# Queries and keys in two fp32r parts, two heads in TensorE's two row halves, and row maxima of two heads at once

## The chip, the core and the metric

The program runs on one NeuronCore of a Trainium2 chip. That core has five engines that run side by side and wait for each other through semaphores: TensorE (PE for its matmuls, PEld for its weight loads), VectorE (DVE), ScalarE (ACT), GpSimd (POOL), and SyncE (SP), which here only issues DMAs. The metric is the device time of one execution in microseconds.

## The reference

Two transformer layers on x of shape (4, 512, 512), in float32:

```python
x = x + attn0(layernorm(x))        # 32 heads of 16, softmax over all 512 keys
x = x + ffn0(layernorm(x))         # one 512x512 product with dequantized weights
x = x + attn1(layernorm(x))        # rotary q and k, causal mask, 32 heads of 16
x = x + ffn1(layernorm(x))         # three 512x512 products with +-1 weights, relu between

# the attention of both layers
scores = einsum('bqhd,bkhd->bhqk', q, k) * hd ** -0.5
probs  = softmax(scores)           # layer 1: scores above the diagonal are -1e30 first
ctx    = einsum('bhqk,bkhd->bqhd', probs, v)
```

## The kernel before

There are six stages, one after the other: projections of layer 0 (`pre_phase`), its attention, its output and feed-forward products (`post0_phase`), and the same three for layer 1. Between two stages all engines meet.

**Projections.** Each of 16 token tiles (128 tokens) is normalized, transposed and multiplied by the three weight matrices. Queries and keys are then transposed so that the 16 numbers of a head lie on partitions, and are split into three bf16 parts that add up to the float32 value. ScalarE copies the high part, VectorE subtracts, ScalarE copies the middle part, VectorE subtracts again (`split`, lines 257 to 261 and 348 to 351). The parts go to DRAM (L228) in `parts_dram`.

**Attention.** A *group* is one batch and eight heads; there are 16 groups in a layer. A group has two *quads* of four heads, and its work is laid out in eight *steps*. Step s works on quad s // 4 and on key tile k = s % 4. In it TensorE does three kinds of product:

- *Score tiles* (`score_tile`, L809) of the **next** group: queries on the rows, keys on the columns, only to find the maximum of each row. One step does the four query tiles of one head. The six pairs of parts (`Q_BLOCKS`, `K_BLOCKS`) are stacked on 96 partitions. VectorE reduces each tile to its row maxima (L738). In layer 1 a product of the identity with a mask (L812) adds the causal mask to the last 128 columns.
- *Shifted tiles* (`shifted_tile`, L820), four in a step, one for each head h: keys on the rows, queries on the columns, from the same 96 rows and three more that subtract the row maximum. ScalarE takes the exponential of each into `probs` (L786); I call these e0 to e3. They use two PSUM banks in turn in layer 0 and three in layer 1, so ST h waits for an exponential two or three back.
- The *weighting* (`weigh`, L836) of the step **before**: the values of four heads, in four column quarters of the array, times `probs` of all four heads, in float32 (eight matmul instructions). It adds up over the four key tiles of a quad in one bank.

In layer 1 GpSimd first sets the probabilities above the diagonal to zero (L710, behind a small gate instruction L707), and the weighting waits for that (`masked`). In steps 1 and 5 ScalarE copies out the finished weighting of a quad (`copy_out`, L776) right behind e0, and the weighting that starts the next quad waits for this copy (`o_copied`).

The maxima go to GpSimd (split into parts, L685 to L694), TensorE (transpose, L845), ScalarE (copy, L772) and by DMA (`place_max`, L641) into the last rows of `q_rows`. SP loads the parts of later groups with twelve DMAs for a quad (L635). The order on every engine is the order of the code: no scheduler moves anything. A stage begins with the score tiles of its first group, which nothing else accompanies.

## Time and profile before

| | |
|---|---|
| time, median of 3 runs | 1399.73 us (1398.68 to 1400.63) |
| span of the profiled execution | 1394.1 us |
| PE busy | 1301.7 us, 93% |
| DVE busy | 935.4 us, 67% |
| ACT busy | 771.6 us, 55% |
| POOL busy | 333.1 us, 24% |

The profile comes from one execution. The span is the time from its first to its last instruction, and the runs' times lie 5.6 us above it, which is what surrounds the span. A matmul's row shows its duration up to its end in PSUM. Matmuls overlap, so the distance between two starts, and not the duration, is what one costs in a row of them. A row "x4" in a timeline merges four instructions and runs from the start of the first to the end of the last.

### The profile page before, as it was taken

How to read it: one execution, taken by the hardware profiler on the slowest of the kernel's cores; microseconds unless marked ns; L12 is line 12 of the kernel's file. 1: busy time of each engine (PE TensorE's matmuls, PEld its weight loads, DVE VectorE, ACT ScalarE, POOL GpSimd, SP SyncE). 2: the span in 40 equal slices, each digit the busy share in tenths (PEclk: the TensorE clock that was granted, in tenths of full speed). 3: DMA queues.
4: the chain of work that ended last, by engine and by line, in shares of the span. 5: the costliest groups of instructions: out<-in, count | busy, mean ns of one | idle time of the engine just before them, and what ended most of it. 6: DMA issues, size and time to landing. Idle time of an engine off the chain costs nothing. (4 is left out here: it accounts for less than half of the span.)

```text
span 1394.1 us, 27684 instructions
## 1 busy us (share of the span) xinstructions
PE 1301.7 (93%) x7872; PEld 756.3 (54%) x7872; DVE 935.4 (67%) x1716; ACT 771.6 (55%) x1571; POOL 333.1 (24%) x739
## 2 busy tenths in 40 slices
PE   7999879999999999979989999569999999989997
PEld 5888612333333333258868888334555555457885
DVE  6767567788888888447656666546777777555553
ACT  4333317777777777732125555146777777734443
POOL 0000046411111111134330000356444444400000
PEclk9999959999999999999999999789999999999999
DMA  5433382222222222031102233642223223111101
GB/s 192 137 91 85 93 175 78 64 69 69 65 60 61 68 69 69 16 91 46 60 1 63 74 90 91 132 104 67 79 87 87 79 86 89 41 45 55 48 29 51
DMA packets 141926, 106.52 MB, mean 76 GB/s; under 512 B 16176, under 2 KB 133296, under 8 KB 141872
## 3 DMA queue, kind: packets, MB, share of 16 engines
q1 hardware_dynamic: 140592, 101.65, 26.3%
q0 software_dynamic: 1280, 4.20, 0.8%
q8 instruction: 28, 0.46, 0.1%
q14 instruction: 26, 0.21, 0.1%
HBM read 67.25 MB, written 29.36 MB: 69 GB/s over the span
## 5 line engine op out<-in xcount | busy, mean ns | idle before, releaser
L738 DVE TENSOR_REDUCE att_row_max<-att_s 128x2 f32<-128x1024 f32 (+4 forms) x768 | 514.5, 727 | 148.6 <-PE att_s L812 76.9
L786 ACT ACTIVATE att_probs<-att_st 128x512 f32<-128x512 f32 (+3 forms) x1024 | 488.7, 519 | 186.7 <-PE att_st L820 175.2
L820 PE MATMUL att_st<-att_q_rows,att_k_rows 99*128 99x512 bf16 (+3 forms) x1024 | 342.3, 347 | 12.7 <-DMA att_q_rows<-att_max_rows 6.9
L809 PE MATMUL att_s<-att_k_rows,att_q_rows 96*128 96x512 bf16 (+3 forms) x1024 | 304.4, 356 | 26.6 <-DMA att_k_rows<-qk_parts 23.5
L836 PE MATMUL att_o<-att_probs,att_v_group 128*32 128x512 f32 (+3 forms) x2048 | 233.2, 527 | 6.5 <-POOL att_probs L710 4.4
L820 PEld LDWEIGHTS att_st<-att_q_rows,att_k_rows 99*128 99x128 bf16 x1024 | 94.3, 98 | 257.6 <-ACT att_probs L786 199.2
L809 PEld LDWEIGHTS att_s<-att_k_rows,att_q_rows 96*128 96x128 bf16 x1024 | 101.0, 100 | 93.5 <-issue 28.0
L812 PE MATMUL att_s<-att_maskb,att_identb 128*128 128x128 bf16 x512 | 116.0, 227 | 0.0
L674 POOL MEMSET att_v_group<- 128x1024 f32 x4 | 3.7, 952 | 350.5 <-issue 350.5
L685 POOL TENSOR_TENSOR att_max_parts<-att_row_max,att_zeros 128x16 bf16<-128x16 f32 x64 | 14.1, 220 | 291.0 <-DVE att_row_max L738 290.9
L710 POOL TENSOR_SCALAR_AFFINE_SELECT att_probs<-att_probs 128x512 f32<-128x512 f32 x128 | 81.2, 634 | 0.0
L836 PEld LDWEIGHTS att_o<-att_probs,att_v_group 128*32 128x32 f32 x2048 | 40.6, 108 | 74.0 <-issue 61.6
L351 DVE TENSOR_TENSOR pre_parts<-pre_rest,pre_parts 128x512 bf16<-128x512 f32 x64 | 44.3, 692 | 44.6 <-ACT pre_parts L261 44.6
L261 ACT ACTIVATE pre_parts<-pre_rest 128x512 bf16<-128x512 f32 x64 | 40.4, 631 | 58.5 <-DVE pre_rest L348 58.5
L772 ACT ACTIVATE att_max_rows<-att_t 12x512 bf16<-12x512 bf16 x64 | 36.5, 570 | 48.2 <-PE att_t L845 48.2
L812 PEld LDWEIGHTS att_s<-att_maskb,att_identb 128*128 128x128 bf16 x512 | 52.2, 102 | 17.1 <-issue 1.8
L744 DVE RECIPROCAL att_sums<-att_t 128x16 f32<-128x16 f32 x64 | 16.5, 257 | 64.4 <-PE att_t L854 64.4
L707 POOL TENSOR_TENSOR att_gate<-att_zeros 128x1 f32<-128x1 f32 x128 | 24.7, 193 | 145.4 <-ACT att_probs L786 145.0
L105 PE MATMUL pre_q<-qkv_w_hi,pre_xT_hi 128*128 128x512 f32 x128 | 55.2, 431 | 4.1 <-DVE qkv_w_lo L378 2.7
L1382 PE MATMUL post_h<-post_act_hi,post1w_signs 128*128 128x512 f32 x128 | 51.4, 402 | 2.2 <-DVE post_act_lo L930 2.2
L105 PE MATMUL pre_k<-qkv_w_hi,pre_xT_hi 128*128 128x512 f32 x128 | 53.1, 415 | 0.0
L107 PE MATMUL pre_q<-qkv_w_hi,pre_xT_lo 128*128 128x512 f32 x128 | 52.5, 410 | 0.0
(143 smaller groups left out, 2171.6 us busy)
## 6 DMA issues: line engine op xcount, KB each, us to landing
qk_parts<-pre_parts SPq DMA_DIRECT2D x96, 256.0 KB, 2.7
att_q_rows<-qk_parts SPq DMA_DIRECT2D x360, 64.0 KB, 2.3
att_k_rows<-qk_parts SPq DMA_DIRECT2D x360, 64.0 KB, 2.3
main_x<-in_L_attn_x SPq DMA_DIRECT2D x16, 256.0 KB, 2.6
post0w_a_tile<-main_heads SPq DMA_DIRECT2D x16, 256.0 KB, 2.6
post1w_a_tile<-main_heads SPq DMA_DIRECT2D x16, 256.0 KB, 2.7
out<-main_x POOLq DMA_DIRECT2D x16, 256.0 KB, 2.3
pre_w_raw<-in_L_attn_attn_qkvw SPq DMA_DIRECT2D x3, 1024.0 KB, 6.2
```

The lines of the kernel that those rows point to most:

```text
L105: pe.matmul(out, lhs_hi, rhs_hi, start=first, stop=False)
L107: return pe.matmul(out, lhs_lo, rhs_hi, start=False, stop=last)
L261: act.activation(parts[:, pair, n, 1, :, at:at + P], rest[:, n, :].rearrange("p (g t) -> p g t", g=KT), ACT.Copy)\
L351: dve.tensor_tensor(parts[:, pair, n, 2, :, at:at + P], piece, parts[:, pair, n, 1, :, at:at + P], ALU.subtract).then_inc(l_done[n], 1)
L710: pool.affine_select(diagonal, diagonal, [[0, QH], [1, P]], ALU.is_ge, 0.0, base=0, channel_multiplier=-1).then_inc(masked, 1)
L738: dve.reduce_max(row_max[:, quad, qt:qt + SPAN, h:h + 1], src, AX_X)\
L786: act.activation(probs[:, s % 2, h, q0:T], st_use(s, h)[0][:, q0:T], ACT.Exp, scale=SCALE)\
L809: mm = pe.matmul(s_bank[qt], q_rows[0:QK_ROWS, buf, h, qt * P:(qt + 1) * P], k_rows[0:QK_ROWS, buf, h, 0:n], start=True, stop=not causal)
L812: mm = pe.matmul(s_bank[qt][:, n - P:n], identb[:, :], maskb[:, :], start=False, stop=True)
L820: mm = pe.matmul(bank[:, q0:T], k_rows[0:MAX_ROWS, buf, h, k * P:(k + 1) * P], q_rows[0:MAX_ROWS, buf, h, q0:T], start=True, stop=True)
L836: mm = pe.matmul(o_bank[32 * h:32 * h + 32, q0:T], v_group[:, par, k, s // QT * QH + h, :], probs[:, s % 2, h, q0:T], start=(k == 0), stop ...
L1382: pe.matmul(h_bank[o % 2][:, :], w, act_hi[:, n, k, :], start=(k == 0), stop=False)
```

## The change

- Queries and keys are split into two fp32r parts instead of three bf16 ones. Three pairs of parts are stacked, which takes 48 partitions, and 50 with the rows for the maxima.
- Even heads lie on partitions 0 to 63, odd heads on 64 to 127, so a score tile or shifted tile uses one row half of TensorE's array. Score tiles of an odd and an even head follow each other.
- A step now does two query tiles of two heads (`Q_ORDER`), and one reduction takes the maxima of both heads. The causal mask is added by two 64-row products for each score tile (L786 of the changed kernel) instead of one 128-row product.
- The order in a step is now ST0, two score tiles, ST1, weighting, ST2, two score tiles, ST3. Both layers have two banks for the shifted tiles.
- The parts are float32 in DRAM. SP waits for all parts before it loads the first, and fills the rows of -1 with 16 small DMAs that GpSimd's memsets filled before. The loops over groups are written out.
- The maxima are split into two parts, so GpSimd does two operations for four and two DMAs place them instead of three.

```diff
-PARTS = 3
+PARTS = 2
-Q_BLOCKS = (0, 1, 2, 0, 1, 0)
-K_BLOCKS = (0, 0, 0, 1, 1, 2)
+Q_BLOCKS = (0, 0, 1)
+K_BLOCKS = (0, 1, 0)
+HALF = 64
...
                     act.activation(parts[:, pair, n, 0, :, at:at + P],
                                    qkT_bank[n][:, :].rearrange("p (g t) -> p g t", g=KT), ACT.Copy)\
                        .then_inc(h_done[n], 1)
-                    act.wait_ge(r_done[n], j + 1)
-                    act.activation(parts[:, pair, n, 1, :, at:at + P],
-                                   rest[:, n, :].rearrange("p (g t) -> p g t", g=KT), ACT.Copy)\
-                       .then_inc(m_done[n], 1)
...
-                load(0, 0, 0)
-                load(0, 0, 1)
-                load(1, 1, 0, quads=2)
                 for pair in range(2):
-                    sp.wait_ge(parts_out[pair], B * 96)
-                place_max(0, 0, 0)
+                    sp.wait_ge(parts_out[pair], B * PART_OUTS)
+                load(0, 0)
+                load(0, 1)
+                sp.wait_ge(ones_set, 3)
+                for odd in range(2):
+                    at = HALF * odd + QK_ROWS
+                    for buf in range(4):
+                        for pair in range(QH // 2):
+                            sp.dma_start(k_rows[at:at + PARTS, buf, pair, :].bitcast(F32), minus[:, :])\
+                              .then_inc(minus_in, 16)
+                load(1, 0)
+                load(1, 1)
+                place_max(0, 0)
...
+                def pair_max(t, s):
+                    quad, first = s // QT, s % QT // 2 * 2
+                    for i, qt in enumerate(Q_ORDER[s % 2]):
+                        n = (qt + 1) * P if causal else T
+                        at = 2 * (STEPS * t + s) + i
+                        dve.wait_ge(s_tile, 2 * at + 2)
+                        dve.reduce_max(row_max[:, quad, qt, first:first + 2], s_banks[:, 2 * i:2 * i + 2, 0:n], AX_X)\
+                           .then_inc(s_max, 1)
...
+                def score_tile(t, s, i, odd):
+                    buf, pair, qt = 2 * (t % 2) + s // QT, s % QT // 2, Q_ORDER[s % 2][i]
                     n = (qt + 1) * P if causal else T
+                    at, bank = HALF * odd, 2 * i + odd
+                    wait(pe, s_max, 2 * (STEPS * t + s) + i - 1)
+                    mm = pe.matmul(s_banks[:, bank, 0:n], q_rows[at:at + QK_ROWS, buf, pair, qt * P:(qt + 1) * P],
+                                   k_rows[at:at + QK_ROWS, buf, pair, 0:n], start=True, stop=not causal)
                     if causal:
+                        for j in range(2):
+                            mm = pe.matmul(s_banks[:, bank, n - P:n], halves[at:at + HALF, j, 0, :],
+                                           halves[at:at + HALF, j, 1, :], start=False, stop=j == 1)
                     mm.then_inc(s_tile, 1)
...
+                    buf, at = 2 * (t % 2) + s // QT, HALF * (h % 2)
+                    wait(pe, exp_done, 4 * STEPS * t + 4 * s + h - 1)
+                    mm = pe.matmul(st_bank[h % 2][:, q0:T], k_rows[at:at + MAX_ROWS, buf, h // 2, k * P:(k + 1) * P],
+                                   q_rows[at:at + MAX_ROWS, buf, h // 2, q0:T], start=True, stop=True)
...
-                        shifted_tile(t, s, buf, 3 if causal else 2)
-                        if s > 0:
-                            weigh(t, par, s - 1)
-                        elif not first:
-                            weigh(t - 1, 1 - par, STEPS - 1)
-                        if not causal:
-                            shifted_tile(t, s, buf, 3)
+                        for i in range(2):
+                            shifted_tile(t, s, 2 * i)
+                            if not last:
+                                score_tile(t + 1, s, i, 1)
+                                score_tile(t + 1, s, i, 0)
+                            shifted_tile(t, s, 2 * i + 1)
+                            if i == 0:
+                                weigh_before(t, s)
```

TensorE, attention of layer 0, one step of the first group before. `att_st` is a shifted tile, `att_s` a score tile, `att_o` the weighting of the step before.

```order
L820 MATMUL att_st<-att_q_rows,att_k_rows 128x512 [waits att0_exp_done] x2
L809 MATMUL att_s<-att_k_rows,att_q_rows 128x512 [waits att0_s_max] x3
L820 MATMUL att_st<-att_q_rows,att_k_rows 128x512 [waits att0_exp_done]
L809 MATMUL att_s<-att_k_rows,att_q_rows 128x512 [waits att0_s_max]
L820 MATMUL att_st<-att_q_rows,att_k_rows 128x512 [waits att0_exp_done]
L836 MATMUL att_o<-att_probs,att_v_group 32x512 [waits att0_exp_done]
```

The same place in the changed kernel:

```order
L795 MATMUL att_st<-att_q_rows,att_k_rows 128x512 [waits att0_exp_done]
L782 MATMUL att_s<-att_k_rows,att_q_rows 128x512 [waits att0_s_max] x2
L795 MATMUL att_st<-att_q_rows,att_k_rows 128x512 [waits att0_exp_done] x2
L782 MATMUL att_s<-att_k_rows,att_q_rows 128x512 [waits att0_s_max] x2
L795 MATMUL att_st<-att_q_rows,att_k_rows 128x512 [waits att0_exp_done]
L811 MATMUL att_o<-att_probs,att_v_group 32x512 [waits att0_exp_done]
```

Each piece ends with a weighting. The "x2" of the second piece is ST3 of one step and ST0 of the next. Before, ST0, ST1 and ST2 of a step stand ahead of the weighting and ST3 behind it; now ST0 and ST1 stand ahead, ST2 and ST3 behind.

TensorE, attention of layer 1, the first group, from one weighting to the next, before:

```order
L820 MATMUL att_st<-att_q_rows,att_k_rows 128x256 [waits att1_exp_done]
L809 MATMUL att_s_2<-att_k_rows,att_q_rows 128x128 [waits att1_s_max]
L812 MATMUL att_s_2<-att_maskb,att_identb 128x128
L809 MATMUL att_s_2<-att_k_rows,att_q_rows 128x384 [waits att1_s_max]
L812 MATMUL att_s_2<-att_maskb,att_identb 128x128
L820 MATMUL att_st<-att_q_rows,att_k_rows 128x256 [waits att1_exp_done]
L809 MATMUL att_s<-att_k_rows,att_q_rows 128x256 [waits att1_s_max]
L812 MATMUL att_s<-att_maskb,att_identb 128x128
L820 MATMUL att_st<-att_q_rows,att_k_rows 128x256 [waits att1_exp_done]
L809 MATMUL att_s<-att_k_rows,att_q_rows 128x512 [waits att1_s_max]
L812 MATMUL att_s<-att_maskb,att_identb 128x128
L820 MATMUL att_st<-att_q_rows,att_k_rows 128x256 [waits att1_exp_done]
L836 MATMUL att_o<-att_probs,att_v_group 32x384 [waits att1_masked]
```

The same step (key tile 2, 256 columns) in the changed kernel:

```order
L795 MATMUL att_st<-att_q_rows,att_k_rows 128x256 [waits att1_exp_done]
L782 MATMUL att_s<-att_k_rows,att_q_rows 128x512 [waits att1_s_max]
L786 MATMUL att_s<-att_halves 128x128 x2
L782 MATMUL att_s<-att_k_rows,att_q_rows 128x512 [waits att1_s_max]
L786 MATMUL att_s<-att_halves 128x128 x2
L795 MATMUL att_st<-att_q_rows,att_k_rows 128x256 [waits att1_exp_done]
L811 MATMUL att_o<-att_probs,att_v_group 32x384 [waits att1_masked]
L811 MATMUL att_o<-att_probs,att_v_group 32x384 x3
L795 MATMUL att_st<-att_q_rows,att_k_rows 128x256 [waits att1_exp_done]
L782 MATMUL att_s<-att_k_rows,att_q_rows 128x128 [waits att1_s_max]
L786 MATMUL att_s<-att_halves 128x128 x2
```

Before, the weighting stands behind all four shifted tiles of the step; now it stands behind two of them, and the third and fourth come after it.

SP at the start of the attention of layer 0, before and then in the changed kernel (`att_minus` holds the -1 that fill the last rows of the keys):

```order
L635 DMA att_q_rows<-qk_parts 16x4x512 x6
L635 DMA att_k_rows<-qk_parts 16x4x512 x6
L635 DMA att_q_rows<-qk_parts 16x4x512 x6
L635 DMA att_k_rows<-qk_parts 16x4x512 x6
L635 DMA att_q_rows<-qk_parts 16x8x512 x6
L635 DMA att_k_rows<-qk_parts 16x8x512 x6
L641 DMA att_q_rows<-att_max_rows 1x4x512 x3
```

```order
L597 DMA att_q_rows<-qk_parts 16x2x512 x6
L597 DMA att_k_rows<-qk_parts 16x2x512 x6
L597 DMA att_q_rows<-qk_parts 16x2x512 x6
L597 DMA att_k_rows<-qk_parts 16x2x512 x6
L627 DMA att_k_rows<-att_minus 2x512 x16
L597 DMA att_q_rows<-qk_parts 16x2x512 x6
L597 DMA att_k_rows<-qk_parts 16x2x512 x6
L597 DMA att_q_rows<-qk_parts 16x2x512 x6
L597 DMA att_k_rows<-qk_parts 16x2x512 x6
L604 DMA att_q_rows<-att_max_rows 2x2x512 x2
```

Ahead of the first placing of maxima stand 36 DMAs before and 64 now.

## Rows read from the trace of the kernel before

**Rows 1.** The page, part 1: busy us of each engine, share of the span, instructions.

```profile
PE 1301.7 (93%) x7872; PEld 756.3 (54%) x7872; DVE 935.4 (67%) x1716; ACT 771.6 (55%) x1571; POOL 333.1 (24%) x739
```

**Rows 2.** Busy time by stretch, then granted clock, DMA share, GB/s; steady attention, both layers.

```profile
352.70:550.90 198.20, 197.74 (x1154) 63.10 (x1153) 160.52 (x161) 155.27 (x289) 31.93 (x104) 1.00 0.22 65
1037.10:1208.00 170.90, 168.57 (x1589) 90.10 (x1586) 130.15 (x326) 128.37 (x324) 80.17 (x253) 1.00 0.27 80
```

**Rows 3.** Timeline, layer 0: start us, duration us, engine, line, operation, count.

```profile
300.91 0.38 PE L820 MATMUL att_st<-att_q_rows,att_k_rows 99*128 99x512 bf16 x1
...
301.13 0.38 PE L809 MATMUL att_s<-att_k_rows,att_q_rows 96*128 96x512 bf16 x1
...
301.33 1.08 ACT L786 ACTIVATE att_probs<-att_st 128x512 f32<-128x512 f32 x2 [0.27 <-PE att_st L820]
301.35 0.38 PE L820 MATMUL att_st<-att_q_rows,att_k_rows 99*128 99x512 bf16 x1
...
301.66 1.07 PE L836 MATMUL att_o<-att_probs,att_v_group 128*32 128x512 f32 x8
...
302.66 0.61 PE L820 MATMUL att_st<-att_q_rows,att_k_rows 99*128 99x512 bf16 x2
...
303.09 0.60 ACT L786 ACTIVATE att_probs<-att_st 128x512 f32<-128x512 f32 x1 [0.67 <-PE att_st L820]
```

**Rows 4.** Timeline, layer 1, around 1100 us.

```profile
1099.65 1.50 ACT L786 ACTIVATE att_probs<-att_st 128x256 f32<-128x256 f32 x4
...
1100.67 0.85 PE L836 MATMUL att_o<-att_probs,att_v_group 128*32 128x384 f32 x8
1101.24 0.19 POOL L707 TENSOR_TENSOR att_gate<-att_zeros 128x1 f32<-128x1 f32 x1 [1.13 <-ACT att_probs L786]
1101.38 0.63 POOL L710 TENSOR_SCALAR_AFFINE_SELECT att_probs<-att_probs 128x512 f32<-128x512 f32 x1
...
1103.06 0.64 PE L836 MATMUL att_o<-att_probs,att_v_group 128*32 128x256 f32 x8
...
1103.63 0.39 PE L820 MATMUL att_st<-att_q_rows,att_k_rows 99*128 99x512 bf16 x1
```

**Rows 5.** Groups of instructions, 960 to 1200 us (layer 1), shapes apart.

```profile
L786 ACT ACTIVATE att_probs<-att_st 128x512 f32<-128x512 f32 x102 | 54.5, 598 | 15.9 <-PE att_st L820 15.9
...
L812 PEld LDWEIGHTS att_s<-att_maskb,att_identb 128*128 128x128 bf16 x404 | 39.6, 98 | 13.4
...
L786 ACT ACTIVATE att_probs<-att_st 128x128 f32<-128x128 f32 x101 | 26.8, 277 | 30.7 <-PE att_st L820 26.1
...
L820 PE MATMUL att_st<-att_q_rows,att_k_rows 99*128 99x128 bf16 x100 | 22.0, 220 | 0.0
```

**Rows 6.** Timeline and then line 1382 alone: fp32r products of 512 columns.

```profile
1364.36 0.50 PE L1382 MATMUL post_h<-post_act_hi,post1w_signs 128*128 128x512 f32 x1 [1.41 <-DVE post_act_lo L930]
1364.70 0.39 PE L1383 MATMUL post_h<-post_act_lo,post1w_signs 128*128 128x512 f32 x1
1364.93 0.39 PE L1382 MATMUL post_h<-post_act_hi,post1w_signs 128*128 128x512 f32 x1
...
L1382 PEld LDWEIGHTS post_h<-post_act_hi,post1w_signs x128: 186/188/192, 1252.4 to 1379.7; 128*128 128x128 f32 x128
```

**Rows 7.** SP's timeline, start of layer 0's attention.

```profile
171.56 0.73 SPq L228 DMA_DIRECT2D qk_parts<-pre_parts  x1
172.96 2.92 SPq L635 DMA_DIRECT2D att_q_rows<-qk_parts  x6
...
196.59 2.04 SPq L641 DMA_DIRECT2D att_q_rows<-att_max_rows  x3
```

**Rows 8.** DMA issues, 155 to 205 us: count, KB each, median us to landing.

```profile
qk_parts<-pre_parts SPq DMA_DIRECT2D x9, 256.0 KB, 3.0
```

**Rows 9.** Busy time by stretch: the starts of both attention stages.

```profile
171.00:209.00 38.00, 24.31 (x59) 4.98 (x63) 23.63 (x22) 5.71 (x9) 16.64 (x20) 0.51 0.85 184
...
882.00:946.00 64.00, 41.67 (x279) 20.04 (x280) 31.46 (x76) 21.32 (x47) 34.65 (x62) 0.71 0.53 113
```

More of the change, by code:

```diff
@@ L596, in attention_phase, with rows_in @@
         sums_done, ctx_done = m.sem("sums_done"), m.sem("ctx_done")
[L597 to L608 removed]
+        QK_DMAS = 4 * len(Q_BLOCKS)
+        Q_ORDER = ((3, 0), (2, 1))
+        def rows_in(t):
+            return 16 * QK_DMAS * (t // 2 + 1)
         post.stage(m)
```

306 lines of the change are left out of this document (130 added, 176 removed).

## The prediction

> **What bounds the kernel now.** I first read the page's busy times: TensorE is busy for 1301.7 of 1394.1 us and no other engine comes near [rows 1]. Then I read the busy time of the two attention stages alone, in windows that hold whole groups. The first window of [rows 2] has eight groups of layer 0 (ACT's 289 instructions are 256 exponentials, 8 x 4 copies and one more), so a step takes 198.2 / 64 = 3.10 us. The second has nine groups of layer 1 (324 = 288 + 36), so a step takes 170.9 / 72 = 2.37 us. TensorE is busy for 99.8% and 98.6% of them, at a granted clock of 1.00 (2.4 GHz). DVE needs 160.5 / 64 = 2.51 us a step in layer 0, and ACT 155.3 / 64 = 2.43 us. So TensorE is the bound, and the reader may expect that less work for it is less time. The third view, the timeline, speaks against this. In layer 0 a weighting starts 0.31 us after the shifted tile ahead of it and the next shifted tile starts 1.00 us after the weighting [rows 3]. In that stretch TensorE can feed nothing to ACT, which idles 0.67 us for the tile behind it. What matters is therefore where in the step the weighting stands, and the change moves it.
>
> **TensorE's work.** In layer 0 two score or shifted tiles next to each other now use different row halves. If they run side by side, eight tiles at 0.22 us (the distance of starts at 300.91 and 301.13, [rows 3]) become four pairs. No row shows two row halves at work. The nearest one is the weighting, whose eight instructions in four column quarters take 1.00 us, where eight in sequence would take at least 8 x 0.22 = 1.76 us, so quarters do run side by side; I take it that halves do too. A pair still needs two weight loads. An fp32r load shows 188 ns against 98 for bf16 [rows 5, 6]. What one costs where nothing hides it is seen in the first product after a stop: its successor starts 0.34 us after it, where the later distance is 0.23 us [rows 6], so 0.11 us. Two loads are then 0.22 us, as long as one product of 512 columns. In layer 0 the eight tiles fall from 8 x 0.22 = 1.76 to 8 x 0.11 = 0.88 us, and TensorE's work by 0.88 us a step. In layer 1 it is eight loads at 0.11 and eight mask products at about 0.05, or 1.3 us, where before four tiles of each kind at an average of 320 columns and four masks took about 1.3 us too; there is nothing to gain. The bounds of a load: not under 0 (hidden wholly), not over 0.19 us (its full duration, if loads don't overlap).
>
> The Trainium skill ("TensorE: Matmul & The Clock Gate", Weight-path perf modes) says that the fast weight load serves 128 bf16 weights but never float32. The two durations above agree, and by this rule fp32r tiles pay for each load where they are short or stand behind a wait.
>
> **The loop in layer 0.** ST(h) now always waits for the exponential two back, and ST2 and ST3 stand behind the weighting. I follow a step from the end of e3 of the step before to the end of its own e3: hand-over 0.05 (estimate from the 0.04 us between a shifted tile's end at 301.29 and e at 301.33), weight load of ST1 0.11, ST1 to weighting 0.31, weighting to ST2 1.00, load of ST2 0.11, ST2's duration and hand-over 0.38 + 0.04, then e2 and e3 back to back 1.08 [rows 3]. The sum is 3.08 us. It holds whatever TensorE has saved, since the score tiles lie in the shadow of the exponentials. In two of eight steps the weighting also waits for ACT's copy of the finished quad, which comes behind e0: e0 starts 0.10 after e3's end, the copy 0.48 later and takes 0.59 (as long as an exponential), so the weighting starts at about 1.22 where it would start at 0.47. That is 0.75 x 2 / 8 = 0.19 us a step. Together 3.27 us against 3.10: **0.17 x 120 steps = 20 us slower** (the first and last group are left out). Without any visible weight load it is 3.05 us, 6 us faster; with loads of 0.19 us it is 3.43 us, 40 us slower.
>
> **The loop in layer 1.** Here the weighting also waits for GpSimd, which waits for e3. Before, four shifted tiles of the next step stood between them; now two do. From the end of e3: to the gate 0.09 (ACT ends at 1101.15, the gate starts at 1101.24), gate 0.14, select 0.63 [rows 4], hand-over 0.05, weighting to ST2: 1.00 at 512 columns, 0.57 at 256 (1103.06 to 1103.63), so a mean of about 0.68 over the four sizes, load of ST2 0.11, its duration 0.30 (between 0.38 and 0.22 [rows 3, 5]) and hand-over 0.04, then e2's start to e3's start, and e3 0.44 (mean of 598 and 277 ns [rows 5]). e3 follows e2 after 0.33 us if ST3 is ready. Between ST2 and ST3 lie two score tiles and four masks, that is three fp32r loads and four bf16 ones, 3 x 0.11 + 4 x 0.05 = 0.53. The sum is 2.81 with 0.33 and 3.01 with 0.53; I take 2.95, nearer the second, since rows show loads in order. Against 2.37 that is 0.58 us a step, over 14 groups of 8 steps **65 us slower**. The first two groups have GpSimd's weight preparation in their way already; I add 3 us for them. The bounds per step: 2.70 without visible loads (0.11 less), 3.2 with loads of 0.19 us: 37 to 93 us.
>
> **The starts of the attention stages.** SP issued its first load at 172.96, right after the last store of parts, and placed the first maxima from 196.59 on [rows 7]. Twelve loads took 5.95 us, or 0.49 each. Now SP waits until all parts have landed: a store lands 3.0 us after its issue [rows 8]. The shorter split ends earlier and the stores of 512 KB for 256 take longer; I take 2.5 us. Ahead of the maxima stand 48 loads at 0.49, and 16 tiny DMAs at 0.5 to 0.68 (the second is a maxima DMA's, 2.04 / 3). That puts the placing at 175.5 + 23.5 + 8 to 11 = 207 to 210, 10 to 13 us later, where it was not waiting for SP before. I take **10 us for each layer, 20 together**, between 4 (if SP issues these faster) and 28. TensorE is at 1.2 GHz here anyway (0.51 and 0.71 granted on the mean of these stretches, [rows 9]).
>
> **At nothing** I cost these. The projections lose one ACT and one DVE operation of three-operation splits, but TensorE is their bound. Maxima in two parts shorten GpSimd's chain, which is a step ahead of its reader. One reduction for two heads is the same in layer 0 (two of 1024 elements a step) and saves DVE a little in layer 1, where it has slack. The written-out loops could cost instruction fetch; steady groups show none. If the covers of the last fail, it is a few us.
>
> The Trainium skill ("TensorEngine Tiling (Array Packing)", Key Properties) says that a change of the tiling mode drains TensorE. The trace agrees: 0.31 us from shifted tile to weighting against 0.22 between like tiles [rows 3]. The count of such changes per step stays at two; only the transposes add some, in TensorE's new slack. By the rule nothing more than that is due.
>
> **Sum.** 1394.1 + 20 + 65 + 3 + 20 = 1502.1 us of span. The median of the runs lies 5.6 us above the span, so **1507 us**.
>
> **Rivals.**
> (a) *The row halves don't run side by side*, since their loads or outputs collide. For it: no row shows it. Against it: column quarters do. Then two score tiles more stand between ST0 and ST1 and between ST2 and ST3, about 0.3 us a step in layer 0 (36 us) and 0.2 in layer 1 (22 us): 1565 us. Chance 0.14.
> (b) *TensorE stays what decides, and its relief reaches the end.* For it: 99.8% busy now. The step would fall to DVE's 2.51 us in layer 0 (-71 us), and in layer 1 to a TensorE of about 2.2 us (-19 us), with the starts +20: 1394.1 - 70 + 5.6 = 1330 us. It decides from the point at which the way from e3 over the weighting to the next e3 takes less than 2.5 us in layer 0; by the rows it would have to lose 0.6 us of 3.1, most of the weighting's 1.00. Chance 0.05. That the two balance within 0.2% (2.8 us, about what a measurement of this kernel tells from no change) needs layer 1's loop at half its price and all loads free: 0.02.
> (c) *The granted clock falls in layer 1.* TensorE now stands still 1 us or so in each step, with half the array in use. For it: in the stretch from 882 to 946 us, with pauses, the clock was 0.71 [rows 9]. Against it: TensorE still works over half of each step. At 1.2 GHz the weighting, ST2 and what is up to ST3 double, about 1.2 us a step: over 112 steps 135 us more, 1640 us. Chance 0.07.
> (d) The forecast: both loops close through the weighting. Chance 0.72; its own range is 1455 to 1545.
>
> The range takes (a) in and leaves (b) and (c) out: 1450 to 1572. Slower by over 0.2%: (a), (c), (d), 0.93. Same 0.02, faster 0.05.
>
> **What would show it.** A group of layer 0 should last about 26 us and of layer 1 about 23.6, TensorE's busy share should fall well below 90% there, with its idle time ahead of the weighting put down to GpSimd's select in layer 1, and ACT's idle time ahead of e2 put down to ST2. ST pairs should start within some 0.1 us of the score tile beside them. The first exponential should come 10 us later in each layer. I am wrong if the steps fall below 3.0 and 2.5 us, or if odd and even tiles start 0.2 us apart at 512 columns (a).

## The result

The changed kernel takes **1605.45 us** (median; 1594.13 to 1621.65) against 1400.18 us beside it: 1.144 times as long, 95% interval 1.137 to 1.151. The forecast was slower, to 1507 us and at most 1572. The direction was right and the size was not: of 205 us the forecast had half. The profile is of the longest of the four runs (1621.65 us); the runs differ in how long the clock stayed at half, with a mean granted clock of 0.844 in this one and 0.871 in the shortest. A part of the page (busy time and share of each engine; then the span in 40 slices, with TensorE's busy tenths and its granted clock in tenths) says why:

```profile
PE 1430.8 (88%) x8384; PEld 870.5 (54%) x8384; DVE 893.9 (55%) x1400; ACT 735.1 (45%) x1507; POOL 291.5 (18%) x605
...
PE   7999568888888888898999849999999988879997
...
PEclk9999669999999997899999955555555599959999
```

From slice 25 to slice 32 TensorE is busy nine tenths of the time, and its clock is at five tenths. That is layer 1's attention. The stretches, with busy time, then granted clock, DMA share and GB/s at the end, answer to [rows 2] and [rows 9]; the first is eight groups of layer 0's steady part, the second and third are five groups of layer 1 each, then come the start of layer 0's attention with the first 21 us of its first group, its last group, and layer 1's long stretch at half clock:

```profile
323.70:534.20 210.50, 183.20 (x1154) 70.76 (x1155) 163.55 (x161) 152.08 (x289) 25.04 (x72) 1.00 0.23 62
1068.30:1238.10 169.80, 164.93 (x1042) 91.59 (x1041) 72.85 (x101) 76.23 (x181) 39.95 (x120) 0.50 0.18 48
1304.60:1420.10 115.50, 97.28 (x1041) 55.66 (x1041) 71.86 (x101) 71.62 (x181) 39.97 (x120) 1.00 0.23 64
...
172.00:234.00 62.00, 33.39 (x113) 12.15 (x114) 30.28 (x29) 12.36 (x22) 16.85 (x21) 0.51 0.47 137
613.00:646.00 33.00, 28.50 (x108) 9.08 (x108) 2.08 (x5) 18.18 (x35) 1.68 (x3) 0.64 0.06 17
...
975.00:1302.00 327.00, 314.69 (x2010) 174.37 (x2007) 139.94 (x191) 147.20 (x349) 96.76 (x253) 0.51 0.18 48
```

The first holds eight groups (256 + 32 + 1 instructions of ACT), so a group of layer 0 takes 210.5 / 8 = 26.3 us for 24.8 before. In layer 1 the same five groups' worth of instructions (181 of ACT, 1041 products) takes 169.8 us at half clock and 115.5 us at the full clock: 34.0 and 23.1 us a group for 19.0 before.

The profiled execution (span 1619.9 us, 225.8 more than before) divides like this. Its first exponential of layer 0 comes 11.3 us later (213.3 for 202.0), layer 0 from there to the start of its last one takes 433.0 for 397.5 us (+35.5), the way to layer 1's first 322.9 for 311.1 (+11.8), layer 1 480.0 for 313.5 (+166.5), and the rest is equal (+0.7). Layer 0's 35.5 are 1.5 x 14 = 21 from steady groups, 5 from the first group and 9 from the last, both of which ran partly at half clock (the rows from 172 and from 613 us). Layer 1's 166.5 would be about 4.1 x 16 = 66 at the full clock; 100 are the clock (its last group too ran mostly at half clock, 29.0 us for 16.0).

The timeline of a step of layer 0 answers to [rows 3] (start, duration, engine, line, operation):

```profile
350.33 0.50 PE L795 MATMUL att_st<-att_q_rows,att_k_rows 50*128 50x512 f32 x1
350.77 1.06 PE L811 MATMUL att_o<-att_probs,att_v_group 128*32 128x512 f32 x8
351.76 0.50 PE L795 MATMUL att_st<-att_q_rows,att_k_rows 50*128 50x512 f32 x1
351.76 0.73 PE L782 MATMUL att_s<-att_k_rows,att_q_rows 48*128 48x512 f32 x2
352.11 0.40 PE L795 MATMUL att_st<-att_q_rows,att_k_rows 50*128 50x512 f32 x1
...
350.44 1.09 ACT L757 ACTIVATE att_probs<-att_st 128x512 f32<-128x512 f32 x2 [0.16 <-PE att_st L795]
352.30 1.09 ACT L757 ACTIVATE att_probs<-att_st 128x512 f32<-128x512 f32 x2 [0.77 <-PE att_st L795]
```

ST2 and the odd head's score tile start together at 351.76, in two row halves, and the next pair starts 0.35 us later, about the 0.11 for a weight load that nothing hides and 0.23 [rows 6]. ACT does e0 and e1 at 350.44, then waits 0.77 us for the ST2 that stands behind the weighting, and does e2 and e3 at 352.30.

In layer 1 the two waits stand where the prediction put them. In the five groups at the full clock, 40 steps, ACT waits for a shifted tile and TensorE's weighting for GpSimd's selection (us in total, times, longest):

```profile
ACT att_probs L757 <- PE att_st L795: 41.6, 60, 1.1
PEld att_o L811 <- POOL att_probs L671: 13.8, 30, 0.6
```

SP's timeline of the start answers to [rows 7]:

```profile
176.05 2.69 SPq L597 DMA_DIRECT2D att_q_rows<-qk_parts  x6
...
188.69 9.90 SPq L627 DMA_DIRECT2D att_k_rows<-att_minus  x16
...
209.81 1.32 SPq L604 DMA_DIRECT2D att_q_rows<-att_max_rows  x2
```

### The profile page after: what moved, and what is told of

Read it like the earlier page. It is cut to its first block and busy times, and to the rows that moved or that the text cites. A ratio compares the mean times of both kernels' runs of the same rounds, so it can differ in the third digit from the quotient of the medians.

```text
span 1619.9 us, 23370 instructions
## 1 busy us (share of the span) xinstructions
PE 1430.8 (88%) x8384; PEld 870.5 (54%) x8384; DVE 893.9 (55%) x1400; ACT 735.1 (45%) x1507; POOL 291.5 (18%) x605
## 5 line engine op out<-in xcount | busy, mean ns | idle before, releaser
L706 DVE TENSOR_REDUCE att_row_max<-att_s 128x2 f32<-128x1024 f32 (+3 forms) x512 | 520.0, 1023 | 351.5 <-PE att_s L786 240.1
L795 PE MATMUL att_st<-att_q_rows,att_k_rows 50*128 50x512 f32 (+3 forms) x1024 | 473.4, 518 | 61.4 <-ACT att_probs L757 40.0
L795 PEld LDWEIGHTS att_st<-att_q_rows,att_k_rows 50*128 50x128 f32 x1024 | 220.4, 228 | 379.5 <-ACT att_probs L757 217.5
L782 PE MATMUL att_s<-att_k_rows,att_q_rows 48*128 48x512 f32 (+3 forms) x1024 | 387.9, 487 | 35.9 <-DMA att_k_rows<-qk_parts 26.1
L811 PE MATMUL att_o<-att_probs,att_v_group 128*32 128x512 f32 (+3 forms) x2048 | 285.9, 638 | 51.2 <-ACT att_o_rows L748 34.2
L782 PEld LDWEIGHTS att_s<-att_k_rows,att_q_rows 48*128 48x128 f32 x1024 | 181.3, 231 | 45.7 <-issue 29.1
L786 PE MATMUL att_s<-att_halves 64*128 64x128 bf16 x1024 | 155.7, 286 | 0.0
L786 PEld LDWEIGHTS att_s<-att_halves 64*128 64x128 bf16 x1024 | 74.4, 127 | 8.9 <-issue 2.3
L830 PE MATMUL att_t<-main_const,att_o_rows 128*128 128x128 f32 x256 | 53.0, 341 | 1.4 <-ACT att_o_rows L748 1.4
L110 PE MATMUL pre_q<-qkv_w_lo,pre_xT_hi 128*128 128x512 f32 x128 | 52.1, 407 | 0.0
```

The source lines that it names most:

```text
L110: pe.matmul(out, lhs_hi, rhs_lo, start=False, stop=False)
L706: dve.reduce_max(row_max[:, quad, qt, first:first + 2], s_banks[:, 2 * i:2 * i + 2, 0:n], AX_X)\
L782: mm = pe.matmul(s_banks[:, bank, 0:n], q_rows[at:at + QK_ROWS, buf, pair, qt * P:(qt + 1) * P], k_rows[at:at + QK_ROWS, buf, pair, 0:n], ...
L786: mm = pe.matmul(s_banks[:, bank, n - P:n], halves[at:at + HALF, j, 0, :], halves[at:at + HALF, j, 1, :], start=False, stop=j == 1)
L795: mm = pe.matmul(st_bank[h % 2][:, q0:T], k_rows[at:at + MAX_ROWS, buf, h // 2, k * P:(k + 1) * P], q_rows[at:at + MAX_ROWS, buf, h // 2, ...
L811: mm = pe.matmul(o_bank[32 * h:32 * h + 32, q0:T], v_group[:, t % 2, k, s // QT * QH + h, :], probs[:, s % 2, h, q0:T], start=k == 0, stop ...
```

## The experiments

Group times are from windows over whole groups, as above. "Half" is a group at a granted clock of 0.50. The last column is the ratio to the kernel before on the same chip, with its 95% interval.

| kernel | us | layer 0, us a group | layer 1, us a group | ratio |
|---|---|---|---|---|
| before | 1400 | 24.8 | 19.0 | |
| changed | 1605 | 26.3 | 23.1, half 34.0 | 1.144 (1.137 to 1.151) |
| e1_order | 1522 | 27.3 | 24.1 | 1.087 (1.085 to 1.090) |
| e2_late1 | 1561 | 26.3 | 22.2, half 33.8 | 1.116 (1.113 to 1.119) |
| e3_repeat | 1655 | 26.3 | 23.8, half 37.4 | 1.181 (1.177 to 1.185) |
| e4_start | 1601 | 26.3 | 23.1, half 33.9 | 1.134 (1.130 to 1.139) |
| e5_full | 1610 | 26.3 | 26.5, half 44.2 | 1.142 (1.138 to 1.146) |
| e6_banks3 | 1479 | 24.6 | 22.0, half 31.2 | 1.059 (1.055 to 1.063) |
| e7_rows48 | 2080 | half 46.9 | half 42.0 | 1.487 (1.483 to 1.490) |
| e8_scale | 1521 | 27.3 | 24.1 | 1.087 (1.084 to 1.090) |
| e9_before48 | 1760 | 25.2 | half 41.3 | 1.257 (1.254 to 1.261) |
| e10_kick | 1547 | 26.3 | 23.1 | 1.107 (1.103 to 1.111) |
| e11_bf16 | 1469 | 24.5 | 22.0 | 1.050 (1.047 to 1.053) |
| e12_best | 1401 | 23.5 | 20.3 | 1.002 (1.001 to 1.004) |
| e13_mixed | 1382 | 23.5 | 19.0 | 0.987 (0.986 to 0.989) |
| e14_layer0 | 1440 | 26.3 | 19.0 | 1.030 (1.028 to 1.032) |

### The order alone

The kernel before, with TensorE's step rewritten:

```diff
+                        v = 2 * t + 2 + quad
                         shifted_tile(t, s, buf, 0)
                         if not last:
-                            for i in range(2 if causal else 3):
-                                score_tile(2 * t + 2 + quad, ahead, s % QT, i)
+                            score_tile(v, ahead, s % QT, 0)
+                            score_tile(v, ahead, s % QT, 1)
                         shifted_tile(t, s, buf, 1)
-                        if causal:
-                            if not last:
-                                score_tile(2 * t + 2 + quad, ahead, s % QT, 2)
-                            shifted_tile(t, s, buf, 2)
-                        if not last:
-                            score_tile(2 * t + 2 + quad, ahead, s % QT, 3)
-                        shifted_tile(t, s, buf, 3 if causal else 2)
                         if s > 0:
                             weigh(t, par, s - 1)
                         elif not first:
                             weigh(t - 1, 1 - par, STEPS - 1)
-                        if not causal:
-                            shifted_tile(t, s, buf, 3)
+                        shifted_tile(t, s, buf, 2)
+                        if not last:
+                            score_tile(v, ahead, s % QT, 2)
+                            score_tile(v, ahead, s % QT, 3)
+                        shifted_tile(t, s, buf, 3)
```

> The kernel before with nothing changed but TensorE's order: the weighting of the step before stands behind ST1 in both layers, with two score tiles between ST0 and ST1 and two between ST2 and ST3; bf16 parts and whole-array tiles stay. Theory L (the loop from e3 over the weighting to ST2 sets the step, whatever the tiles are made of): in layer 1 a step of 2.7 to 2.9 us at the full clock for 2.37 before, in layer 0, where bf16 weight loads cost nothing visible, about 3.1 to 3.2. Rival W (the weight loads of fp32r and the work of the row halves make the difference): both steps stay within 0.05 us of before. On the clock: if the pauses alone make it fall, this kernel too has stretches at 0.5 in layer 1 and takes over 1480 us; if it takes the half-array tiles as well, the clock stays at 1.00 and the time is 1440 to 1480 us.

It measured 1522 us, 27.3 and 24.1 us a group. The order alone, the weighting's place with the score tiles around it, costs 2.5 us a group in layer 0 and 5.1 in layer 1, more than the whole change at the full clock (1.5 and 4.1). Theory L stands: all the rest of the change together gives 1.0 us a group back in both layers. My sizes were low: 3.41 us a step in layer 0 for "3.1 to 3.2" and 3.01 in layer 1 for "2.7 to 2.9". With whole-array tiles two score tiles stand one after the other between ST2 and ST3, so e3 waits too. I had tied a time over 1480 us to a falling clock and a steady clock to 1440 to 1480 us; the time was over 1480 with the clock at 1.00 in the steady groups, because the loops cost more than I had put in. Who waits for whom in twelve groups of its layer 1 (us in total, times, longest):

```profile
ACT att_probs L786 <- PE att_st L820: 98.2, 144, 1.2
PEld att_o L836 <- POOL att_probs L710: 73.9, 96, 1.0
```

Once in each of the 96 steps TensorE waits for GpSimd's selection and then ACT for TensorE. The window over five of these groups has the full clock:

```profile
1204.40:1325.20 120.80, 99.76 (x884) 49.09 (x881) 75.33 (x181) 75.18 (x180) 44.14 (x140) 1.00 0.19 60
```

TensorE is busy for 83% of it, about as in the changed kernel at the full clock (84%). So pauses of this size don't by themselves bring the clock down when whole-array tiles read 96 rows.

### The weighting late in layer 1

```diff
-                            if i == 0:
+                            if i == int(causal):
                                 weigh_before(t, s)
```

> The changed kernel with the weighting behind ST3 in layer 1, as it stood before; layer 0 unchanged. Theory L: GpSimd's selection is then hidden, TensorE no longer stands still for it, a full-clock step of layer 1 falls from 2.89 to about 2.7, and the shorter pauses leave the clock at 1.00 more often: 1500 to 1560 us. Rival (two banks for the shifted tiles close the loop wherever the weighting stands): step 2.85 to 2.95 at the full clock, the stretches at half clock stay, and the time stays within 1590 to 1620 us. Layer 0 stays at 26.3 us a group in both.

1561 us. At the full clock a group takes 22.2 for 23.1 us, a step 2.78: near theory L's 2.7, but 19.0 is far away. By the order of the code, with two banks ST0 of the next step waits behind the weighting instead of ST2, so the loop moves more than it opens; no run shows this wait singly. What gained most of the 45 us is the clock. From the start of layer 1's attention the changed kernel stayed at half clock for 372 us, but for 7 us in between, and left it in its tenth group; this one stayed for 231 us and left it in its sixth. The changed kernel, then this one:

```profile
930.50:974.90 44.40, 19.29 (x136) 11.40 (x136) 15.97 (x23) 5.24 (x8) 5.03 (x14) 0.50 0.46 129
974.90:981.70 6.80, 5.25 (x62) 2.99 (x59) 3.53 (x5) 3.55 (x11) 1.79 (x5) 1.00 0.02 4
981.70:1302.50 320.80, 310.04 (x1952) 171.64 (x1952) 136.41 (x187) 143.69 (x339) 95.35 (x250) 0.50 0.18 49
```

```profile
924.00:1155.00 231.00, 206.99 (x1291) 116.67 (x1292) 92.95 (x132) 89.92 (x210) 69.69 (x171) 0.50 0.21 62
```

### More work for TensorE off the loop

```diff
-                    mm = pe.matmul(st_bank[h % 2][:, q0:T], k_rows[at:at + MAX_ROWS, buf, h // 2, k * P:(k + 1) * P],
-                                   q_rows[at:at + MAX_ROWS, buf, h // 2, q0:T], start=True, stop=True)
+                    for again in range(3 if causal and h == 1 else 1):
+                        mm = pe.matmul(st_bank[h % 2][:, q0:T], k_rows[at:at + MAX_ROWS, buf, h // 2, k * P:(k + 1) * P],
+                                       q_rows[at:at + MAX_ROWS, buf, h // 2, q0:T], start=True, stop=True)
```

> The changed kernel, but in layer 1 ST1 is computed three times in a row into the same bank (the same result each time) in the time in which TensorE waits for the selection. It is pure extra work off the loop. Theory C (the clock falls because TensorE does too little): the clock stays at 1.00 through the steady groups of layer 1, a group there takes 23 to 24 us throughout, and the time falls to 1490 to 1520 us although TensorE does more. Rival (the clock falls for another reason, such as the pauses' length or the whole chip's state): the half-clock stretch of some 320 us stays, groups there take 35 us, and the time rises to 1600 to 1650 us.

1655 us: theory C as I put it has fallen. TensorE had more to do in its pauses, and the clock stayed at half all the same, from the start of the stage for 387 us. That is little more than the changed kernel's 372, with groups of 37.4 us for 34.0; both kernels left half clock in their tenth group:

```profile
930.00:1317.00 387.00, 362.07 (x2188) 212.17 (x2189) 148.56 (x204) 146.79 (x339) 97.04 (x253) 0.50 0.18 52
```

### Work over the whole array

```diff
+                    if causal and h == 1:
+                        for again in range(2):
+                            pe.matmul(st_bank[1][:, :], halves[:, 0, 0, :], halves[:, :, :, :].rearrange("p a b c -> p (a b c)"),
+                                      start=True, stop=True)
                     mm = pe.matmul(st_bank[h % 2][:, q0:T], k_rows[at:at + MAX_ROWS, buf, h // 2, k * P:(k + 1) * P],
                                    q_rows[at:at + MAX_ROWS, buf, h // 2, q0:T], start=True, stop=True)
```

This adds two products once a step, ahead of ST1 alone (h is 1 only there); the expectation below speaks wrongly of ST3 as well.

> The changed kernel, but in layer 1 two bf16 products of the whole array (128 rows, 512 columns, constants) stand right ahead of every ST1 and ST3 and write the bank that it then overwrites. That is about 0.43 us more work for TensorE twice a step, the first time in a pause. In the run with ST1 and ST3 repeated as half-array tiles the half-clock stretch stayed. Theory F (what is missing in layer 1 is work over the whole array): now the clock stays at 1.00 through the steady groups, which take 25 to 28 us, and the time is 1480 to 1560 us. Rival (no extra work helps, the stretch belongs to the loop's pauses or to how the layer starts): a stretch of 200 us or more at half clock in layer 1 stays, groups there take over 36 us, and the time is over 1620 us.

The result lies between theory F and its rival and meets neither. It took 1610 us, as slow as the changed kernel, since the products cost 3.4 us a group. The clock rose at the start of the layer for 27 us, fell back although the whole-array products were there, stayed at half for about 137 us, and then stayed up:

```profile
977.40:1004.60 27.20, 22.37 (x204) 11.85 (x207) 12.83 (x17) 13.51 (x33) 19.06 (x34) 1.00 0.21 55
1005.00:1140.00 135.00, 130.54 (x669) 61.79 (x684) 44.63 (x61) 47.48 (x111) 31.89 (x84) 0.50 0.14 37
1141.00:1440.00 299.00, 281.22 (x2444) 144.26 (x2484) 156.17 (x219) 168.88 (x408) 89.85 (x270) 1.00 0.21 57
```

### Fewer rows, everything else equal

The first experiment's kernel with `[0:ROWS_USED]`, that is 48, for `[0:QK_ROWS]` and `[0:MAX_ROWS]` in score and shifted tiles, and `scale=SCALE / 64`:

> The kernel before with the weighting behind ST1, as in the first experiment, but score and shifted tiles read 48 partitions only, for 96 and 99. It leaves out half of the pairs of parts and the subtraction of the maxima (the exponential's scale is divided by 64 so that nothing overflows), so its output is not the reference's. Every instruction keeps its columns, its place and its waits. Theory F (the granted clock follows how much of the array works): layer 1 now gets a half-clock stretch of over 100 us, with groups of over 30 us, where the first experiment had 24.1 us throughout. Rival (the clock does not ask how many rows work): no such stretch, layer 1 at 23.5 to 24.5 us a group and a time within 1% of the first experiment's 1522 us.

Its control has the scale alone:

> Control for the kernel that read 48 partitions: the same kernel (bf16, weighting behind ST1) with its 96 and 99 rows, and with the exponential's scale divided by 64, so its output is not the reference's. If the rows used made the clock fall there, this one runs like the first experiment: 1515 to 1530 us, no long stretch at half clock. If the changed values in the weighting did, it takes over 1900 us like the kernel with 48 rows.

And the kernel before, in its own order, with 48 rows:

> The kernel before in its own order, where TensorE has hardly a pause, with 48 partitions read by score and shifted tiles and the scale divided by 64 (half of the pairs of parts and the maxima left out, the output is not the reference's). Theory F (the clock follows the rows that work, pauses or not): half clock in layer 1 at least, and in layer 0 too if its weightings don't suffice; over 1700 us. Rival (it takes pauses and half rows together): the clock stays at 1.00 in the steady groups and the time is 1395 to 1410 us.

The first took 2080 us, the control 1521, the last 1760. Eight groups of layer 0 and five of layer 1 of the first, then eight and five of the last:

```profile
387.30:762.30 375.00, 374.33 (x1153) 86.49 (x1152) 167.87 (x161) 164.68 (x289) 32.06 (x104) 0.50 0.11 34
...
1673.10:1883.00 209.90, 209.90 (x881) 61.91 (x879) 81.75 (x181) 78.32 (x181) 44.42 (x140) 0.50 0.12 34
```

```profile
329.30:531.10 201.80, 201.24 (x1154) 60.89 (x1153) 161.82 (x161) 155.28 (x289) 31.89 (x104) 1.00 0.21 63
...
1355.70:1562.30 206.60, 206.60 (x881) 60.31 (x880) 80.79 (x180) 79.42 (x180) 44.24 (x142) 0.50 0.12 35
```

The same instructions with the same columns and waits, and the clock is at half for whole layers. Both layers of the first kernel, and layer 1 of the last, show it. The control excludes the changed exponentials as the cause. The last kernel excludes pauses as a condition for staying at half clock: there TensorE is busy for all 206.6 of 206.6 us. What was changed between a layer at full and one at half clock is, apart from what the control excludes, only how many rows work. The Trainium skill ("TensorE: Matmul & The Clock Gate", Part 1) says that the chip sets this clock by how busy TensorE has been. Its busy share in the profile does not bear that out: 100% busy stands beside 0.50 here, and 83% beside 1.00 in the order experiment. Fewer rows are not enough by themselves either: the last kernel's layer 0 began at half clock for 89 us, for 37 before, and then kept the full clock with 48 rows (the row from 329 us).

### A push at the start

```diff
+                    if causal and t < 2 and h % 2:
+                        for again in range(4):
+                            pe.matmul(st_bank[1][:, :], halves[:, 0, 0, :], halves[:, :, :, :].rearrange("p a b c -> p (a b c)"),
+                                      start=True, stop=True)
```

> The changed kernel with four bf16 products of the whole array ahead of ST1 and of ST3, in the first two groups of layer 1 only. Theory S (the layer starts at half clock and its own work cannot lift it, but once lifted it stays): the clock rises within the first two or three groups and the rest run at 23.1 us a group to the end: 1490 to 1530 us. Rival (the work of the steady groups itself pulls the clock down): after the extra work ends the clock falls back within a few groups, a half-clock stretch of 150 us or more follows, and the time is 1580 us or more.

1547 us, 58 less than the changed kernel, with 128 more products of 512 columns in the first two groups (which took 42.6 and 38.6 us). The layer's start, and then everything to the last group:

```profile
924.00:975.00 51.00, 25.52 (x148) 12.69 (x148) 16.04 (x23) 5.13 (x8) 5.03 (x14) 0.50 0.40 114
976.00:1346.00 370.00, 319.81 (x3187) 174.78 (x3184) 212.43 (x295) 213.70 (x534) 138.40 (x377) 1.00 0.23 62
```

Theory S holds for this push. The unchanged work of the steady groups kept the full clock after it (12 groups at 23.1 us), and in the changed kernel it stayed at half clock for over nine groups (327 / 34.0). The time missed my 1490 to 1530 by 17 us, less than the push itself costs: 128 products at 0.22 us are 28 us (an estimate from the distance of starts in [rows 3]). So the same step runs at two paces, and how the stage starts has a say in which. The start alone does not settle it: the clock rose for 7 us in the changed kernel and for 27 us in the kernel with two whole-array products a step (the rows from 974.90 and from 977.40), and fell back both times. Every kernel begins its attention stages at half clock, here with TensorE busy for 25.5 of 51 us; in the kernel before, the first groups lifted the clock.

### The parts of the rest

The start, reordered (36 DMAs ahead of the maxima, the 16 tiny ones on ACT):

```diff
-                for pair in range(2):
-                    sp.wait_ge(parts_out[pair], B * PART_OUTS)
                 load(0, 0)
                 load(0, 1)
-                sp.wait_ge(ones_set, 3)
-                for odd in range(2):
-                    at = HALF * odd + QK_ROWS
-                    for buf in range(4):
-                        for pair in range(QH // 2):
-                            sp.dma_start(k_rows[at:at + PARTS, buf, pair, :].bitcast(F32), minus[:, :])\
-                              .then_inc(minus_in, 16)
                 load(1, 0)
+                place_max(0, 0)
                 load(1, 1)
-                place_max(0, 0)
...
+                act.wait_ge(ones_set, 3)
+                for odd in range(2):
+                    at = HALF * odd + QK_ROWS
+                    for buf in range(4):
+                        for pair in range(QH // 2):
+                            act.dma_start(k_rows[at:at + PARTS, buf, pair, :].bitcast(F32), minus[:, :])\
+                               .then_inc(minus_in, 16)
                 copy_max(0, 0)
```

> The changed kernel with the start of the attention stages reordered: the 16 small DMAs of -1 are issued by ACT, which is idle there, and the second quad of group 1 is loaded behind the first maxima, so 36 DMAs and not 64 stand ahead of them on SP. If SP's queue is what delays the start, the first exponential of layer 0 comes 9 to 10 us earlier (203 for 212.9 us) and the same in layer 1, 18 to 20 us in all on top of what the clock does. If the start is bound by something else (landing of the parts, maxima), it moves by under 3 us.

The wait for all parts is gone as well, but the first load went out at 176.53 us for 176.05, so that is not what gained. Layer 0's first exponential came at 202.7 us for 213.3, and the way from layer 0's last to layer 1's first shrank by 10.3 us (312.6 for 322.9). SP's queue was what delayed the starts (of the two layers' 23.1 us, 20.9 went away). The time fell by 4 us only, inside the spread that the half-clock stretch gives both kernels (1594 to 1622 and 1584 to 1623), so the gain is read from the profile.

bf16 for fp32r in the changed kernel (`BF16` as the type of `parts`, `q_rows`, `k_rows`, `minus`, `max_rows` and `parts_dram`; less precise):

> The changed kernel with its queries, keys, maxima and rows of -1 in bf16 instead of fp32r: the same tiles, rows, order and waits, less precise (two parts of 8 bits), DMAs of half the size. It prices the fp32r weight loads. By the prediction two unhidden loads of 0.11 us lie in layer 0's loop and one, with some of three more, in layer 1's: groups of 24.3 to 25.0 us for 26.3 in layer 0, and 20.7 to 22.2 for 23.1 at the full clock in layer 1. Rival (loads are hidden, or 32-bit tiles cost nothing more): 26.0 to 26.5 and 22.8 to 23.3. The half-clock stretch in layer 1 should be there as in the changed kernel, since the rows are the same.

24.5 us a group in layer 0: 1.8 us in eight steps, 0.22 a step, which is the size of the two unhidden loads of 0.11 us in the sum. Layer 1 went from 23.1 to 22.0, 0.14 a step. Against my expectation its clock stayed up, with the same rows:

```profile
892.00:933.00 41.00, 16.15 (x136) 7.83 (x136) 15.95 (x23) 5.24 (x8) 5.03 (x14) 0.50 0.30 84
960.00:1266.00 306.00, 235.47 (x2876) 116.53 (x2876) 197.49 (x277) 195.31 (x497) 117.81 (x341) 0.99 0.14 36
```

So rows are not all that decides. Why the bf16 form leaves half clock within its first two groups, and what ends the stretch of the fp32r forms, after 96 us in the kernel that follows and after up to 387 us in the others, is open.

Three banks for shifted tiles and three for score tiles (`tile % 3`, each reduced alone), weighting behind ST3:

> The changed kernel with three banks for the shifted tiles and three (for four) for the score tiles, which VectorE then reduces head by head, and with the weighting behind ST3 in both layers. Theory B (two banks and the weighting's place close the loops; TensorE's relief is real): a group of layer 0 takes 22.5 to 24 us for 26.3, below the 24.8 of before, and one of layer 1 at the full clock 20 to 21.5 us. Rival (the fp32r half-array tiles themselves cost it, by weight loads that nothing hides): layer 0 stays at 25.5 to 26.5 us a group, and layer 1 at the full clock at 22 to 23. Whether layer 1 falls to half clock is open: it did so in every kernel with half-array tiles so far.

24.6 and 22.0 us: layer 0's loop opened by 1.7 us a group, not by the 2.3 or more that I expected, because the score tiles now wait for VectorE (us in total over 250 us of layer 0). Layer 1 opened by 1.1, to the 22 that the rival had:

```profile
PEld att_s L784 <- DVE att_row_max L707: 66.5, 81, 0.9
```

Four score tiles, three shifted ones, the weighting and the transposes would take nine PSUM banks, where the changed kernel uses eight. The clock rose early here, in fp32r and with the same rows:

```profile
897.00:992.60 95.60, 75.13 (x461) 45.19 (x462) 41.50 (x97) 29.07 (x66) 33.34 (x69) 0.50 0.31 85
```

### Put together

All of this with bf16 parts:

> Everything together that helped: two bf16 parts, three banks each for shifted and score tiles, the weighting behind ST3 in both layers, and the reordered start. If the three gains add up (weight loads gone, loops not closed by two banks, no 10 us at each start), layer 0 takes 22.5 to 24 us a group for 24.8 of before, layer 1 19.5 to 21 for 19.0, and the time is 1375 to 1405 us. Rival (the banks of the score tiles, which three kernels' worth of work now shares, set the step): layer 0 stays at 24.5, layer 1 at 21 to 22, and the time is 1415 to 1450 us.

1401 us, within 0.2% of before: layer 0 gains 1.3 us a group and layer 1 loses 1.3. Then the change in one layer only, each layer with its own projections:

> The change made in layer 0 alone (fp32r parts, halves, new order, new start); layer 1 and its projections as before. It splits the loss by layer. If layer 1 with its half-clock stretch is what costs, this kernel takes 1400 + 10.9 for the start + 5 for group 0 + 1.5 x 15 = about 1438 us, between 1432 and 1446, and the other 165 us are layer 1's. If part of the loss comes from both layers together, it is over 1450 us.

1440 us, as expected: layer 0 costs 40 us and layer 1 the other 165, and nothing that shows is carried over (layer 1's groups take 19.0 us, as before). And the best layer 0 with the old layer 1:

> Layer 0 with everything that helped (two bf16 parts in row halves, three and three banks, weighting behind ST3, reordered start), and layer 1 whole as it was before (three bf16 parts, whole array, its own projections). If the layers are independent, as their group times suggest, it is before with 16 groups of 23.5 for 24.8 us: 1.3 x 16 = 21 us less, some back for group 0 at half clock (31.1 for 27.0 us): 1378 to 1388 us. Rival (the two layers' stages are coupled, by the clock or the DMA queue): 1395 to 1405 us.

**1382 us**, 0.987 (0.986 to 0.989) of before, 1.3% less than before. It pays for that with precision: layer 0's queries and keys have two bf16 parts for three. Its windows over eight groups of layer 0 and five of layer 1:

```profile
302.30:490.30 188.00, 159.34 (x1157) 43.56 (x1154) 168.42 (x289) 144.93 (x288) 25.02 (x72) 1.00 0.15 35
...
1097.40:1192.40 95.00, 93.62 (x885) 50.06 (x882) 72.36 (x182) 71.36 (x180) 44.76 (x141) 1.00 0.26 76
```

## Why the prediction was wrong

**The step that failed is the weighing of rival (c), with its chance of 0.07, and a sum that has no term for the clock.** I had it that "TensorE still works over half of each step", and took that to keep the clock. It worked for far more than half (164.9 of 169.8 us in steady groups of layer 1), and the clock was at half all the same, for 327 us in one stretch. The clock cost 100 us, most of what separates the profiled run's 1622 us from 1507. The price of the rival was sized nearly well: 1.2 us a step against 34.0 - 23.1 = 10.9 us a group, 1.36 a step. It did not last over the whole layer, so the time came out below my 1640. The misjudgement was to look at the pauses, of which I had rows, and to give little to "half the array in use", which stood in the same sentence; the kernels with 48 rows show that fewer rows alone can hold the clock down. Whether that is the whole reason in the changed kernel stays open, since the bf16 form and the form with three banks left half clock early with the same rows. I also counted nothing for the last group of a layer, which lost 9 us in layer 0 and 13 in layer 1, both partly at half clock, and 3 us for the first ones, which lost 5 in layer 0 and 16 in layer 1 (two groups).

**The loop in layer 0** held: 3.27 us a step predicted, 26.3 / 8 = 3.29 measured. From e3's end (350.44 - 0.16 = 350.28) to the end of the next e3 the timeline has 3.11 us for my 3.08. Weighting to ST2 took 0.99 for 1.00. The two loads are not where I put them: ST1 starts 0.05 us after e3's end, for 0.16 with the load, but the weighting starts 0.44 after ST1 for 0.31; and ST2 lasts 0.50 for 0.38. What they cost together, 0.22 a step, the bf16 run shows. The multiplication had a slip: 14 groups are 112 steps, not 120, which makes 19 us and not 20. The order experiment shows that the loop itself, not the fp32r tiles, is the cause.

**The loop in layer 1** held at the full clock: 2.95 predicted, 2.89 measured, with the waits where they were said to be. In the order experiment, with bf16 tiles, it was even 3.01. The upper bound was put too low: with loads of 0.19 us the terms of the sum make 3.33 us and not 3.2.

**The starts** held: 20 us predicted, 11.3 + 11.8 measured, and the cause (SP's 64 DMAs for 36) is shown by the reordered start. Loads began at 176.05 (said: 175.5) and the placing at 209.81 (said: 207 to 210).

**Costed at nothing**: the projections and the written-out loops cost nothing that shows. With the start reordered, the way from layer 0's last exponential to layer 1's first is 1.5 us longer than before, and what lies after the last exponential differs by 0.7 us.

**Rival (a)** is excluded: tiles of the two halves start within 0.01 us of each other. **Rival (b)** is excluded too, since TensorE fell to 87 and 84% busy at the full clock. Its core, that TensorE's relief is real, showed when banks and order were changed as well: 24.6 us a group in layer 0 with fp32r, and 23.5 with bf16 parts, for 24.8.

## What to carry to other kernels

When TensorE is the bound and a change relieves it, follow the loop of waits that each engine's program order closes: here a new order, with a long product ahead of two short ones, cost more than all that the cheaper products saved. When a change makes products use fewer rows, put the lower clock into the forecast as a case with real weight, even where TensorE stays busy, and look at the granted clock of each stretch before explaining anything else. And take a change apart by stage: one layer gained what the other lost.

## What I had not expected of the hardware

- TensorE at 100% busy and at half clock through a whole layer (206.6 of 206.6 us at 0.50), where its tiles read 48 partitions for 96 and 99.
- Two lasting paces of one and the same loop: 34.0 us a group at half clock, which held for over nine groups, and 23.1 us at the full clock, which held for twelve after some whole-array products in the first two groups.
- Repeating half-array tiles in TensorE's pauses did not bring the clock back: half clock lasted 387 us from the start of the stage for 372, into the tenth group in both kernels.
